# Reordering the opening, the shared expert and the row buffers of a two-layer SSM and mixture-of-experts kernel

### What is the reference?

```python
x = L0_attn_x                                  # [8, 2048, 1024]
xn = _layernorm(x)
x = x + _L0_attn_ref(xn, ...) + _L0_ffn_ref(xn, ...)
xn = _layernorm(x)
x = x + _L1_attn_ref(xn, ...) + _L1_ffn_ref(xn, ...)

# L0_attn: gated state-space scan
u, gate = split(xn @ W_in.T)
b_t = u @ W_state.T ;  dt = min(softplus(u @ W_dt.T + b_dt), 10)
decay = clip(exp(-dt * (softplus(A_log) + 1e-4)), 0, 1)
h = d_t * h + (1 - d_t) * b_t                  # over the tokens
z = (hs @ W_C.T) * silu(gate) + xn * D ;  out = z @ W_out.T
# L0_ffn: 8 experts as low-rank changes of one common FFN (F = 4096), top 2
# L1_attn
x_b = xn @ b_w.T + b_b ;  h = lam * h + (1 - lam) * x_b ;  out = hs @ c_w.T + c_b
# L1_ffn: 16 experts (1024 -> 512 -> 1024), top 4 of them, and one shared expert
y = einsum('tei,eid,te->td', silu(xt @ w1[e]) * (xt @ w3[e]), w2, c)
z = silu(xt @ ws1) * (xt @ ws3) @ ws2          # shared, inner width 1024
out = y + z
```

### What does the change do?

- Opening: the weights `wsd`, `wun` and `wga` are asked for at once instead of behind token tiles, and tiles 8 to 15 wait for `wga`; two rounds of the gate (`gate(0)`, `gate(1)`) run between the token blocks instead of behind them; the statistics of later tiles are computed between gate steps.
- Layer 1: all four token blocks of the shared expert run ahead of the experts. Blocks 1 to 3 of its result are kept in the place of tokens in `XNT` that are no longer read. `ws3` is loaded once. The multiplication that finds the token of each row (`token_of_rows`), the weights of the blocks (`block_weights`, the former end of `places`) and the last four scans run between steps of the shared expert. The copy of the row indices and the loads for the experts follow from there.
- Experts: seven row buffers `XR` instead of two, so the rows of block p + 7 are asked for when block p is transposed; four buffers `YB` instead of three.
- Tail: only the output product and the sum, with 12 buffers for gathered rows instead of 7, four banks of PSUM at another place, and still two `XT` tiles; `cw` and `ws2` are loaded into buffers that come free three and two blocks before the end of the experts.
- Casts of the expert weights: 5 instead of 11 in the opening, 29 instead of 25 between the FFN steps, 8 instead of 4 during the down products, 6 instead of 8 behind that (48 in all).

```diff
-        SHA = [at(f"SHA{i}", o, [128, 8, 512]) for i, o in enumerate(
-            (O_STR, O_XNT + 48 * KB, O_XNT + 72 * KB, O_XNT + 96 * KB))]
+        SHA0 = at("SHA0", O_STR, [128, 8, 512])
+
+        SHA = [SHA0[:, :, :]] + [XNT[:, :, 512 * i:512 * i + 512] for i in range(3)]
...
-        XR = [at(f"XR{i}", OB + 2 * KB * i, [128, D]) for i in range(2)]
-        XRT = [at(f"XRT{i}", OB + (4 + 2 * i) * KB, [128, 8, 128]) for i in range(2)]
-        ES = [at(f"ES{i}", OB + (8 + i) * KB, [128, 512]) for i in range(2)]
-        EA = [at(f"EA{i}", OB + (10 + i) * KB, [128, 512]) for i in range(2)]
-        EAT = [at(f"EAT{i}", OB + (12 + i) * KB, [128, 4, 128]) for i in range(2)]
-        YB = [at(f"YB{i}", O_STR + (38 + 2 * i) * KB, [128, 512], F32) for i in range(3)]
-
-        WS3B = at("WS3B", O_WD, [128, 8, 1024])
-        CW = at("CW", O_WD + 24 * KB, [128, 8, 1024])
-        WS2 = at("WS2", O_WD + 48 * KB, [128, 8, 1024])
-        NYG = 7
-        YG = [at(f"YG{i}", (O_WD + (72 + 4 * i) * KB) if i < 6 else OB, [128, D], F32) for i in range(NYG)]
-        XT = [at(f"XT{i}", OB + (4 + 4 * i) * KB, [128, D], F32) for i in range(2)]
-        CB = at("CB", O_STR + 38 * KB, [128, D], F32)
-        S2R = [at(f"SP{i}", O_STR + (42 + i) * KB, [128, 512]) for i in range(3)]
+        NXR = 7
+        XR = [at(f"XR{i}", OB + 2 * KB * i, [128, D]) for i in range(NXR)]
+        XRT = [at(f"XRT{i}", OB + (14 + 2 * i) * KB, [128, 8, 128]) for i in range(2)]
+        YB = [at(f"YB{i}", OB + (18 + 2 * i) * KB, [128, 512], F32) for i in range(4)]
+        ES = [at(f"ES{i}", OB + (26 + i) * KB, [128, 512]) for i in range(2)]
+        EA = [at(f"EA{i}", OB + (28 + i) * KB, [128, 512]) for i in range(2)]
+        EAT = [at(f"EAT{i}", OB + (30 + i) * KB, [128, 4, 128]) for i in range(2)]
+
+        CW = at("CW", O_WD + 72 * KB, [128, 8, 1024])
+        WS2 = at("WS2", O_WD, [128, 8, 1024])
+        NYG = 12
+        YG = [at(f"YG{i}", O_WD + (24 + 4 * i) * KB, [128, D], F32) for i in range(NYG)]
+        XT = [at(f"XT{i}", OB + 4 * KB * i, [128, D], F32) for i in range(2)]
+        CB = at("CB", OB + 8 * KB, [128, D], F32)
...
+                if i == 8:
+                    sync.wait_ge(*w_in["wga"].val(0))
...
-            sync.wait_ge(*ea_ready.val(NP - 1))
-            sync.wait_ge(*at_ready.val(NP - 1))
+                    sync.dma_start(out=ysd[b * 128:(b + 1) * 128, dh * 512:(dh + 1) * 512], in_=YB[n % 4][:, :]
+                                   ).then_inc(*y_out[n % 4].inc(n, 16))
+            sync.wait_ge(*rt_full.val(NP - 1))
             for i in range(2):
                 sync.dma_start(out=XT[i][:, :], in_=x1d[i * 128:(i + 1) * 128, :]
                                ).then_inc(*xt_in[i].inc(i, 16))
-            for n in range(2 * NP - 3, 2 * NP):
-                sync.wait_ge(*y_out[n % 3].val(n))
...
-        CAST_AT = list(range(12, NFC, 2)) + list(range(NFC + 3, 2 * NFC, 2))
+        CAST_AT = [n for n in list(range(12, NFC)) + list(range(NFC + 3, 2 * NFC)) if n % 5 in (0, 2, 4)]
...
-            pool.wait_ge(*xs_in[3].val(3))
             load_w(pool, "wsd", WSD, 2048, 2048)
             load_w(pool, "wun", WUN, 8192, 2048)
-            for i in range(8, NT):
-                pool.wait_ge(*xs_in[i % 8].val(i))
             load_w(pool, "wga", WGA, 8192, 2048)
             pool.dma_start(out=WC[:, :], in_=W["wc"]).then_inc(*w_in["wc"].inc(0, 16))
             load_w(pool, "gw0", GW0, 64, 64)
+            for i in range(8, NT):
+                pool.wait_ge(*xs_in[i % 8].val(i))
...
-            for n in (0, 4, 7):
+            for n in (4,):
...
-            for n in (8, 12, 15, 16):
+            for n in (12, 16):
...
-            for n in (20, 23, 24, 28):
+            for n in (20, 24):
...
-                            for t in (1, 4):
+                            for t in (0, 2, 4, 6):
...
-            for t in (3, 6):
+            for t in (1, 3, 5, 7):
...
+            for p in range(NXR):
+                load_rows(p)
+            pool.wait_ge(*g1_v.val("wix"))
+            pool.wait_ge(*wcat_out.val(0))
             load_expert(pool, 0, 0)
-            pool.wait_ge(*sa_ready.val(7))
-            pool.wait_ge(*ss_ready.val(7))
             load_expert(pool, 1, 0)
             pool.wait_ge(*h_ready.val(7))
-            pool.wait_ge(*s3_full.val((0, 7)))
+            load_expert(pool, 3, 0)
+            pool.wait_ge(*s3_full.val((3, 7)))
             load_expert(pool, 2, 0)
-            load_expert(pool, 3, 0)
             for p in range(NP):
-                if p + 2 < NP:
+                if p + NXR < NP:
                     pool.wait_ge(*rt_full.val(p))
-                    load_rows(p + 2)
+                    load_rows(p + NXR)
                 if 1 <= p and p + 3 < NP:
                     pool.wait_ge(*ey_full.val(2 * (p - 1) + 1))
                     load_expert(pool, (p + 3) % NS, (p + 3) // NS)
 
-            for s, nm, dst in ((3, "", None), (0, "ws3", WS3B), (1, "cw", CW), (2, "ws2", WS2)):
-                if dst is not None:
-                    last = max(p for p in range(NP) if p % NS == s)
-                    pool.wait_ge(*ey_full.val(2 * last + 1))
-                    load_w(pool, nm, dst, 8192, 2048, "ws3b" if nm == "ws3" else nm)
-
-            for n in range(2 * NP - 3, 2 * NP):
-                pool.wait_ge(*y_out[n % 3].val(n))
+            pool.wait_ge(*ey_full.val(2 * (NP - 4) + 1))
+            load_w(pool, "cw", CW, 8192, 2048)
+            pool.wait_ge(*ey_full.val(2 * (NP - 3) + 1))
+            load_w(pool, "ws2", WS2, 8192, 2048)
+
+            for n in range(2 * NP - 4, 2 * NP):
...
             trans(0)
+            trans(1)
             fold()
-            trans(1)
             bd(0)
+            bd(1)
+            gate(0)
             trans(2)
-            bd(1)
+            bd(2)
+            gate(1)
             trans(3)
-            bd(2)
             bd(3)
-            gate(0)
-            gate(1)
...
+            for tb in range(NTB):
+                shared(pe, tb)
+            experts(pe)
+            pe.wait_ge(*w_in["cw"].val(0))
+            pe.wait_ge(*w_in["ws2"].val(0))
+            for n in range(32):
+                out1(pe, n)
...
-            shared(pe, 0, WS3)
-            experts(pe)
-            pe.wait_ge(*w_in["ws3b"].val(0))
-            shared(pe, 1, WS3B)
-            pe.wait_ge(*w_in["cw"].val(0))
-            pe.wait_ge(*w_in["ws2"].val(0))
-            for tb in range(NTB):
-                pe.wait_ge(*sa_ready.val(8 * tb + 7))
-                for n in range(8 * tb, 8 * tb + 8):
-                    out1(pe, n)
-                if tb + 2 < NTB:
-                    shared(pe, tb + 2, WS3B)
-
-        def shared(pe, tb, w3):
+
+        def shared(pe, tb):
             for ic in range(8):
                 n = 8 * tb + ic
-                if n == 8:
-                    pe.wait_ge(*rt_ready.val(NP - 1))
-                    pe.wait_ge(*es_ready.val(NP - 1))
-                    pe.wait_ge(*ea_ready.val(NP - 1))
+                if n == 5:
+                    token_of_rows(pe)
...
-                pe.wait_ge(*xr_in[p % 2].val(p))
+                pe.wait_ge(*xr_in[p % NXR].val(p))
                 if p >= 1:
                     pe.wait_ge(*rt_ready.val(p - 1))
                 else:
-                    pe.wait_ge(*ss_ready.val(7))
+                    pe.wait_ge(*ss_ready.val(31))
                 for dc in range(8):
-                    m = pe.transpose(pb(0)[:, dc * 128:(dc + 1) * 128], XR[p % 2][:, dc * 128:(dc + 1) * 128],
...
+                    if tb < 2 and 4 <= ec < 8:
+                        stats_of_tile(4 * (tb + 2) + ec - 4)
...
-            stats(0)
-            minus_mean(0)
-            stats(1)
-            minus_mean(1)
+            for tb in range(2):
+                for j in range(4):
+                    stats_of_tile(4 * tb + j)
+                aggregate(tb)
+                minus_mean(tb)
             fold()
-            stats(2)
             bd(0)
+            bd(1)
+            gate(0)
+            aggregate(2)
             minus_mean(2)
-            stats(3)
-            bd(1)
+            bd(2)
+            gate(1)
+            aggregate(3)
             minus_mean(3)
-            bd(2)
             bd(3)
-            gate(0)
-            gate(1)
...
-            scan1(vec, 0)
-            scan1(vec, 1)
+            for ec in range(4):
+                scan1(vec, ec)
             places(vec)
-            for ec in range(2, 6):
-                scan1(vec, ec)
-            vec.wait_ge(*inv_full.val(0))
-            vec.wait_ge(*xn_out[1].val(15))
-            vec.tensor_copy(IDX[:, :], PS[7][:, 0:NB]).then_inc(*g1_v.inc("idx"))
-            for ec in range(6, 8):
-                scan1(vec, ec)
-            shared_vector(vec, 0)
+            for tb in range(NTB):
+                shared_vector(vec, tb)
...
-            shared_vector(vec, 1)
```

(108 more changed lines are left out.)

8 lines of the change are left out of this document (removed).

### Where does the old version spend its time?

How to read it: one execution, slowest core, us unless ns; L and a number is a source line. 1 busy time by engine, 2 the same in 40 slices (tenths; PEclk the granted TensorE clock), 3 DMA queues, 4 the chain that set the end, 5 groups by cost and what they waited for, 6 DMA issues and landing times.

```text
span 2254.9 us, 28453 instructions; the slowest of 8 cores (2188.1 to 2254.9 us)
## 1 busy us (share of the span) xinstructions
PE 1858.2 (82%) x9404; PEld 869.5 (39%) x9404; DVE 931.2 (41%) x1430; ACT 469.1 (21%) x737; POOL 334.2 (15%) x402
## 2 busy tenths in 40 slices
PE   2696759999999899999999477778888786877894
PEld 2342324444444444444444233334444343433341
DVE  3352325555542255555325932222222222215646
ACT  3521102222211222222113112222222222200000
POOL 0200001000000000000001112222222222213323
PEclk9798879999999999999999788889899898888997
DMA  7968875688844288887338964656545556497547
GB/s 185 184 105 156 157 164 103 114 123 123 121 107 130 66 120 121 123 123 112 94 112 133 111 193 160 208 203 207 172 164 175 184 164 209 148 216 229 172 166 251
DMA packets 94445, 344.31 MB, mean 153 GB/s; under 512 B 19360, under 2 KB 19616, under 8 KB 85472
## 3 DMA queue, kind: packets, MB, share of 16 engines
q0 software_dynamic: 52112, 235.31, 52.6%
q1 hardware_dynamic: 42192, 107.18, 13.6%
HBM read 577.41 MB, written 123.21 MB: 311 GB/s over the span
## 4 chain that ended last, share of the span: by engine, by line
PE 60%; DMA 24%; DVE 9%; issue 4%; ACT 2%; POOL 1%; DVEq 0%; SPq 0%; ACTq 0%; POOLq 0%
PE PS L995 19%; DMA XR<-xnd,IDX 11%; PE PS L1071 10%; PE PS L1199 9%; DMA x1p<-XS 5%; PE PS L1234 5%; DVE XT L1691 3%; PE PS L1011 2%; PE PS L997 2%; PE PS L1004 2%; DMA WS<-ws 2%; DMA XT<-x1d 2%; PE PS L1180 2%; PE PS L1192 2%; PE PS L887 2%
## 5 line engine op out<-in xcount | busy, mean ns | idle before, releaser
L995 PE MATMUL PS<-XNT,STR 128*128 128x512 bf16 x2048 | 487.4, 381 | 3.2 <-DVE XAALL L1386 2.6
L1199 PE MATMUL PS<-EW,XRT 128*128 128x512 bf16 x1264 | 325.1, 404 | 11.1 <-DMA EW<-wcat,WIX 9.8
L995 PEld LDWEIGHTS PS<-XNT,STR 128*128 128x128 bf16 x2048 | 197.7, 98 | 234.8 <-issue 12.3
L1435 DVE TENSOR_TENSOR AR<-PS,SR 128x512 bf16<-128x512 f32 x256 | 176.1, 688 | 246.0 <-ACT SR L814 232.9
L814 ACT ACTIVATE SR<-PS 128x512 bf16<-128x512 f32 x256 | 139.5, 595 | 530.6 <-PE PS L997 522.8
L1545 DVE TENSOR_TENSOR EA<-PS,ES 128x512 bf16<-128x512 f32 x79 | 54.6, 692 | 455.4 <-PE PS L1199 455.4
L1071 PE MATMUL PS<-WD,ACTT 128*128 128x512 bf16 x1024 | 230.6, 384 | 0.2 <-issue 0.2
L1199 PEld LDWEIGHTS PS<-EW,XRT 128*128 128x128 bf16 x1264 | 126.8, 103 | 157.9 <-issue 39.9
L1192 PE MATMUL PS<-identb_s,XR 128*128 128x128 bf16 x632 | 54.6, 237 | 131.8 <-DMA XR<-xnd,IDX 131.8
L1234 PE MATMUL PS<-EW,EAT 128*128 128x512 bf16 x632 | 151.9, 384 | 1.0 <-ACT EAT L798 1.0
L512 POOL DMA_INDIRECT EW<-wcat,WIX x79 | 79.2, 1003 | 458.1 <-PE PS L1234 423.8
(11 more groups left out here) (211 smaller groups left out, 1910.4 us busy)
## 6 DMA issues: line engine op xcount, KB each, us to landing
wcat<-w POOLq DMA_DIRECT2D x48, 1024.0 KB, 15.7
ysd<-YB SPq DMA_DIRECT2D x158, 256.0 KB
STR<-st POOLq DMA_DIRECT2D x64, 608.0 KB, 9.0
XS<-x SPq DMA_DIRECT2D x32, 512.0 KB, 10.8
WD<-wd POOLq DMA_DIRECT2D x16, 512.0 KB, 10.9
x1p<-XS SPq DMA_DIRECT2D x16, 512.0 KB, 9.7
XST<-x1p SPq DMA_DIRECT2D x16, 512.0 KB, 3.6
x1d<-XST SPq DMA_DIRECT2D x16, 512.0 KB, 3.1
```

The costliest lines, as they stand in the source:

```text
L995: pe.matmul(bank[:, :], lhsT=w[:, k * 1024 + dc * 128:k * 1024 + (dc + 1) * 128], rhs=XNT[:, dc, tok], start=dc == 0, stop=False)
L1199: m = pe.matmul(PS[bank][:, :], lhsT=XRT[p % 2][:, dc, :], rhs=w[:, lo + dc * 512:lo + (dc + 1) * 512], start=dc == 0, stop=dc == 7)
L1435: vec.tensor_tensor(AR[n % 4][:, :], PS[2 + i % 2][:, :], SR[n % 3][:, :], OP.mult).then_inc(*a_ready.inc(n))
```

### How long did it take before?

| what | before |
|---|---|
| time, median of 3 (lowest to highest) | 2247.64 us (2241.97 to 2248.87) |
| the profiled execution: time, span of its slowest core | 2256.43 us, 2254.9 us |
| spans of the eight cores | 2188.1 to 2254.9 us |
| busy: PE, DVE, ACT, POOL | 82%, 41%, 21%, 15% |
| HBM read, written | 577.41 MB, 123.21 MB |

### What happened to the run time?

Run time went down by 6.0%.

The changed kernel took 2108.46 and 2111.15 us. The ratio to the kernel before is 0.9401, 95% interval 0.9358 to 0.9444, so the change takes off about 134 us. The prediction was 2124 us, between 2070 and 2185.

What follows compares the result with a forecast made beforehand. The prediction took TensorE to be bound differently in each stage: experts -85, their later start +60, tail -74 and opening -25 us sum to -124 us, so 2124 us, between 2070 and 2185.

Steps and rivals of the forecast that it cites:

- A third of the wait for rows returns as one for weights: Experts: seven buffers end the 131.8 us wait for gathered rows, but a third returns as a wait for weights.
- Saved among the experts: about 85 us: Experts: the term for waits for gathered rows that go, less those returning for weights, -85 us.
- The experts start 60 us later: Ahead of the experts: three shared blocks cost 84 us, overlapped with routing and scans on VectorE; term +60 us.
- The ring of two XT tiles sets the tail, 203 us: Tail: two tiles take 22.2 us, sixteen 178; with 25 us for first gathers and weights 203 us, term -74 us.
- The load of `ws2` leaves the tail, and 42.49 us of waiting for it with that: Tail: the load of WS goes; 42.49 us of waiting for it are counted within the 74 us saved there.
- The shared expert ahead of the experts gains 14 us net: Three shared blocks moved out of the tail: +60 us ahead of the experts, -74 us in the tail.
- The opening gains 25 us, by gate rounds in idle time and six fewer casts: Opening: gate rounds fill TensorE's idle time (busy 46.3 of the first 110 us), six fewer casts free stores; -25 us.
- Every wait for rows returns as one for weights: Slower way: also experts 60 us later, tail still 277 us, FFN casts undo the opening; 2300 us, chance of slower 0.03.

### Why was the prediction right, and where it was not?

The main cause of the 134 us is the number of row buffers. With two, the gather of a block's rows was issued right behind the load of that block's weights; behind a load that brought new weights one gather took 11.97 us to land instead of 5.0 in the median, and TensorE stood still for 6.5 us. On the slowest core there were 20 such waits, 131.8 us in all. With five buffers put into the kernel before, and only some small tiles moved to make room, the experts fell from 635.2 to 527.2 us (medians over the cores) and the kernel to 2151.8 us, from 2255.8 on that chip. With two instead of seven in the changed kernel the experts rose from 516.5 to 612.2 us and the kernel to 2214.5 us. With three they took 519.1 us, no wait for rows was above 1.1 us, and the kernel took 2118.5 us: what counts is that a block's gather is issued ahead of the load of its own weights, one block of 5.85 us earlier, not how many gathers lie in store. The gathers themselves are as slow as before: each still follows a load of weights in the queue, with a median flight of 4.7 us, and one behind a load of new weights took 14.2 us. They are only no longer waited for.

By the Trainium skill, "DMA: Bandwidth & Descriptors", section "Two DMAs through the same engine are not ordered", within one queue of one DMA engine descriptors start in order. The 11.97 us and the 14.2 us behind a load of new weights, against a median of 5.0 us, agree with it.

That the forecast, 124 us less, came close to the 134 measured is in part luck, since errors cancelled: the term for the experts was 34 us too small, and those for the tail and the opening 14 and 4 us too large (medians of the stages). Point by point:

- **"A third of the wait for rows returns as one for weights": the mechanism is right, the share is about a fifth.** A third of 131.8 is 44 us. In the median over the cores 123.7 us of waiting for rows are gone, and the wait for weights rose by 27 us, from 8.9 to 36.2; on core 1 it rose by 20.0, from 9.8 to 29.8. The reason given holds: weights that were needed late landed 14.9 us after their issue, and the two blocks that pass until they are needed take 5.85 us each.
- **"Saved among the experts: about 85 us": the term was too small; it is 118.7 us.** About 97 us of it is less idle time of TensorE (medians over the cores), 12 more than forecast, since less waiting returned. The other 20 us were left out: they are the clock. Behind two waits that were looked at, eight products took 3.3 and 3.6 us instead of 1.89, at a granted clock of 0.50. On core 1 the same products were busy for 499.9 us at a granted clock of 0.89 before, and for 473.4 us at 0.98 after: 26.5 us that no row of waits shows. The short waits for weights still cost this: 3.57 us for eight products behind a wait of 4.61 us. By the Trainium skill, "TensorE: Matmul & The Clock Gate", Part 1: The HAM clock gate, TensorE runs at 1.2 GHz after idling and returns to 2.4 GHz once busy; the trace agrees with both.
- **"The experts start 60 us later": right.** The stretch from `x_b` to the first expert product grew by 59.8 us, though three blocks of the shared expert hold 84 us of products: about 21 us of TensorE's idle time went. One wait of 30.1 us, for an output of ScalarE that itself waited for a scan on VectorE, is gone, and one for a result of VectorE grew from 3.7 to 12 us. No run tells the moved scans from the moved products.
- **"The ring of two XT tiles sets the tail, 203 us": the number was near (207.1), the mechanism was only a part of it.** With four tiles the tail fell by 12 us only, with DMA busy for 0.91 of it; with half of the gathered rows and two tiles it fell by 27 us. The store and the load of a tile were read as fixed times (22.2 us for a round of two tiles), but they are long because the gathers run beside them: with half of these a store took 2.8 us in the median instead of 7.3 on core 5. By the ring alone four tiles should have taken off 22 to 42 us.
- **"The load of `ws2` leaves the tail, and 42.49 us of waiting for it with that": misread.** 42.49 us was the flight of the load, beside which TensorE computed; TensorE waited 1.9 us for it on that core, after 12.9 us for `ws3`. The load of `ws2` is still there, and TensorE now waits 12.0 to 24.6 us for it, since no product of the shared expert runs beside it.
- **"The shared expert ahead of the experts gains 14 us net": by the medians it gains nothing (+59.8, -60.4).** The forecast was worked out from the slowest core of the kernel before, whose tail of 279 us was 11 above the median; on that core it is +59 and -76. The tail without these products is busier with transfers (DMA share 0.85 on the slowest core, 0.70 before), which fits products that had run beside transfers; no run isolates this move.
- **"The opening gains 25 us, by gate rounds in idle time and six fewer casts": the sum was near (21.2), the parts were wrong.** With the old order and the redistributed casts the opening took 282.3 us. So the six casts that left it are worth 41.7 us in the old order, and the new order costs 20.5 with these casts gone. The idle time was read from TensorE alone (46 us busy of the first 110). The gate rounds did not fill it: on core 5 TensorE was busy for 45.9 of the first 110 us after and 46.6 before, and for 12 us less in the 50 us behind that. ScalarE and VectorE run in program order too, and the normalization of later blocks now stands behind gate steps. The last statistics came at 138 us instead of 71, TensorE's wait for normalized tiles was 70.4 us instead of 41.0, and the sums that end the opening began at 168.0 us instead of 147.5.
- **"Every wait for rows returns as one for weights", the way to a slower time, did not happen.** A block's weights are used later than its rows, which are transposed while the block ahead of it is worked on: on core 1 a wait for weights is now 2.5 us long in the mean (29.8 us in 12), and one for rows was 6.6. The tail did not stay at its 277 us either (202.5 on that core), nor did the casts among the FFN steps undo the opening.

The casts moved into the FFN cost little there: both rounds take 873.0 us instead of 871.6, and 872.2 to 876.4 us in the five other kernels with the redistributed casts.

### What carries over to other kernels?

When a small transfer that is needed soon stands behind a large one in a queue, give it one buffer more, so that it is asked for one step earlier and may land late; here a third buffer did what seven did, though the gathers took as long as before. Work moved into an engine's idle time is only free if the other engines' program order does not delay what the next stage needs: count its effect on each engine, not on the idle one alone. And read the length of a store or load in a busy stretch as a result of the traffic, not as a property of the ring that it belongs to.

### What did the runs show of the hardware that was not expected?

- A wait of TensorE costs more than its length. On core 1 the experts with 20 waits of 6.6 us were busy for 26.5 us more than with 12 waits of 2.5 us, for the same products, at a granted clock of 0.89 instead of 0.98.
- The casts that GpSimd issues from memory to memory (1 MB written each) are dear where transfers are the limit and nearly free where TensorE is: six of them made 41.7 us of the opening, 7 us each, and four more among the FFN steps and four more in the down products took at most about 5 us (871.6 and 872.3 us in the two kernels without them, 872.2 to 876.4 in the six with them).
- In a busy stretch more transfers in flight made each of them slower. With four tiles instead of two in the tail the DMA share rose from 0.85 to 0.91, the median flight of a gather from 8.8 to 13.3 us and that of a load from 6.2 to 11.6 us (core 5), and the tail became 12 us shorter.
